# Counting sort of a graph kernel: a fourth of the one-hots on GpSimd, the comparisons shared with ScalarE, the scatters moved into later stages

## The chip, the cores and the metric

The kernel runs on one core of one Trainium2 chip. The time is device time of one launch, in microseconds (us), the median of three runs. Engines are named as in the profile: PE (TensorE), DVE (VectorE), ACT (ScalarE), POOL (GpSimd), SP (SyncE, which here only issues DMAs).

## What is computed

Four graph layers in a row on 50,000 nodes with 64 channels and 25,000 edges, each with a layer norm in front and its input added behind. The last one is a truncated series of a sparse operator, and its segment sums run over the source nodes, though the edges come sorted by destination:

```python
x = x + _L0_gnn_ref(h, edge_index, ...)   # mean of messages per node
x = x + _L1_gnn_ref(h, edge_index, ...)   # degree-normalised sum
x = x + _L2_gnn_ref(h, edge_index, ...)   # attention
x = x + _L3_gnn_ref(h, src, dst, edge_weight, t)
# in L3, 4 times 20 terms:
segment_sum(edge_w[:, None] * v[edge_dst], edge_src, num_segments=n)
```

So the kernel first sorts the edges by source. The sorted list is read only in the last stage.

## The kernel before

`program` (L2580) runs the stages one after the other, with a barrier of all engines and a clearing of the stage's semaphores between them: prepare, plan_items, sort_by_source, first_norm, then edge_sums and node_update for layers 0 and 1, attention_sums, node_update for layer 2, and diffuse. Within a stage each engine runs its own list of instructions, written out by hand, and waits on semaphores; an engine that waits holds up all that stands behind it in its list, and so does the DMA queue of SP and of POOL.

**The sort** (L1751 to L2021) is a counting sort. The key of an edge is its source node, split into a lane (one of 128) and a tile (one of 392). The edges are 200 blocks of 128, one edge a partition, taken in 50 sets of four blocks.

*First sweep* (L1882 to L1893, L1978 to L1988). For each set DVE makes one-hots: one tensor_tensor for the lanes of all four blocks (L1884, 128x512) and a tensor_scalar for the tiles of each (L1888, 128x392). PE multiplies lane one-hot by tile one-hot into a histogram in PSUM, four matmuls a set (L1986). The one-hots of the first 30 sets (KEPT) stay in SBUF; the other 20 go to a ring of two buffers, so from set 32 on DVE waits until set g-2 has been counted (`set_counted`).

*Between the sweeps* DVE turns the histogram into the start of each node's part of the list (L1900 to L1916).

*Second sweep.* For each set of 512 edges:

- SP loads two rows, spread over all partitions: the set's keys (`key_row`, L1828) and lanes (`lane_row`, L1829), two sets ahead, as soon as set g-2 has been compared by DVE and measured by ACT.
- ACT turns the lanes into a transposed one-hot with two activations, `measure` (L1957, Square) and `turn_lanes` (L1964, Relu), and copies the starts to bf16 (`start_hi`, L1973). `measure` is issued two sets ahead.
- DVE makes the low part of the starts (`start_lo`, L1945), remakes the one-hots of the sets that were not kept (from set 30 on), and compares each edge's key with those ahead of it: `compare` (L1918), four scalar_tensor_tensor of 128, 256, 384 and 512 columns with an accumulator, one per block, against the row of keys times a mask.
- PE adds the set's counts to the starts (L1999 to L2002) and spreads the starts to the edges (L2010, L2011).
- DVE picks each edge's start (`pick`, L1931, four a set), and adds the edges ahead to get its place (`place`, L1935).
- POOL then scatters the set's four blocks of records into `list0` in DRAM, 128 records of 16 bytes each: one indirect DMA per block, 200 in all (L2019). At its end it waits for all of them.

The wait that lets the starts go round is short in code:

```python
pick(g)
if g + 1 < SETS:
    v.wait_ge(hi_ready, g + 2)
    nc.vector.tensor_tensor(start_lo[1 - g % 2][:, :], ...).then_inc(lo_ready, 1)
    compare(g + 1)
```

**first_norm** (L449 to L667) has no work for POOL. **node_update** (L1704 to L1717 for POOL) runs 14 rounds of 28 tiles in layers 0 and 1; in layer 0 POOL has one product per round (L1712), which waits for the round's loads and for DVE's `inv_count`, and PE waits for it. In both layers POOL's rounds are a hardware loop.

Of the kernel before, what the change touches and what calls it, by code (L numbers as in the profile page):

```python
# [20 lines left out]
P = 128  # L21
# [427 lines left out]
def first_norm(nc, net):  # L449
# [5 lines left out]
    with ExitStack() as ctx:  # L455
# [37 lines left out]

        with nc.Block() as block:
# [128 lines left out]
            def _(act):  # L623
# [43 lines left out]
                step(None, at(0, LAST))  # L667

# [471 lines left out]
def node_update(nc, net, layer, sums=None):  # L1140
# [19 lines left out]
    with ExitStack() as ctx:  # L1160
# [63 lines left out]

        def summed(number, columns=slice(0, C)):

            return sums[:, bass.ds(G * number, G), columns]
# [13 lines left out]
        with nc.Block() as block:  # L1241
# [463 lines left out]
            def _(pool):  # L1705
                if layer < 2:
                    with pool.Fori(0, SUPER // 2) as t:
                        for s in range(2):
                            pool.wait_ge(loaded[s], 16 * in_loads * (t + 1))
                            if layer == 0:  # L1710
                                pool.wait_ge(deg_ready, 2 * t + s + 1)
                                nc.gpsimd.tensor_tensor(Z[s][:, :, C:P], summed(2 * t + s),  # L1712
                                                        inv_count[s][:, :].unsqueeze(2).to_broadcast([P, G, C]), ALU.mult).then_inc(z_ready, 1)
                            else:
                                nc.gpsimd.tensor_tensor(A[s][:, :, :], summed(2 * t + s), Z[s][:, :, C:C + 1].to_broadcast([P, G, C]), ALU.mult)
                                pool.drain()
                                nc.gpsimd.tensor_tensor(A[s][:, :, :], A[s][:, :, :], Z[s][:, :, 0:C], ALU.add).then_inc(z_ready, 1)  # L1717
# [33 lines left out]
def sort_by_source(nc, net):  # L1751
    with ExitStack() as ctx:
# [7 lines left out]
        def sem(name):  # L1760
# [13 lines left out]
        rec = sb("rec", [P, BLOCKS, 4], I32)  # L1774
        place = sb("place", [P, BLOCKS], I32)
# [10 lines left out]
        equal = [sb(f"equal{q}", [P, (q + 1) * P], BF16) for q in range(SET)]  # L1786
# [19 lines left out]
                 "filled", "cleared", "measured", "lane_ready", "hi_ready", "lo_ready", "summed", "found", "ranked", "compared", "placed",  # L1806
                 "scattered", "pool_turn", "pe_turn")
        (loaded, made, hot, set_counted, node_counted, node_summed, below_ready, node_ends_ready, node_ends_stored,
         filled, cleared, measured, lane_ready, hi_ready, lo_ready, summed, found, ranked, compared, placed,
         scattered, pool_turn, pe_turn) = map(sem, names)  # L1810
        row_loaded = [sem(f"row_loaded{s}") for s in range(2)]
        N_LOADS = 8

# [5 lines left out]
        with nc.Block() as block:  # L1819
            @block.sync  # L1820
            def _(sp):
# [36 lines left out]
                for g in range(2, SETS):  # L1858
                    sp.wait_ge(compared, g - 1)
                    sp.wait_ge(measured, g - 1)  # L1860
                    load_rows(g)
# [784 lines left out]
```

## Time and profile before

| what | value |
|---|---|
| median of 3 runs | 5067.32 us (5066.86 to 5072.46) |
| the profiled execution | 5073.71 us, its span 5071.9 us |
| busy over the span | PE 3166.0, DVE 2682.8, ACT 1032.5, POOL 2865.8 us |
| the sort, by its windows | about 82 to 486 us of the span |
| mean granted TensorE clock | 0.594 |

The span runs from the first to the last instruction that was profiled; the rest of the execution's time lies around it. Times within the trace are us from the start of the span. A row of a group of instructions gives busy time and the mean duration of one (in ns) before the bar, and behind it the engine's idle time ahead of them with what ended it. A row of a timeline gives start and duration. An instruction's duration can overlap the next one's on the same engine, so the cost of one in a row of them is read from start to start.

### The profile page before, as it was taken

How to read it: one execution, taken by the hardware profiler on the slowest of the kernel's cores; microseconds unless marked ns; L12 is line 12 of the kernel's file. 1: busy time of each engine (PE TensorE's matmuls, PEld its weight loads, DVE VectorE, ACT ScalarE, POOL GpSimd, SP SyncE). 2: the span in 40 equal slices, each digit the busy share in tenths (PEclk: the TensorE clock that was granted, in tenths of full speed). 3: DMA queues.
4: the chain of work that ended last, by engine and by line, in shares of the span. 5: the costliest groups of instructions: out<-in, count | busy, mean ns of one | idle time of the engine just before them, and what ended most of it. 6: DMA issues, size and time to landing. Idle time of an engine off the chain costs nothing. (4 is left out here: it accounts for less than half of the span.)

```text
span 5071.9 us, 57187 instructions
## 1 busy us (share of the span) xinstructions
PE 3166.0 (62%) x11864; PEld 1974.8 (39%) x11864; DVE 2682.8 (53%) x6366; ACT 1032.5 (20%) x1952; POOL 2865.8 (57%) x2538
## 2 busy tenths in 40 slices
PE   2664735555699688775777647777726666555434
PEld 1221524444577577553222225555512222222113
DVE  5997731111255332265777727778755555444323
ACT  0232421111122111121222213333312222111100
POOL 0374038888311486133777768777507777787641
PEclk7776565555555555555555555555558888676665
DMA  4322631111256211153222242433311111233215
GB/s 163 128 75 67 250 142 22 22 22 22 58 147 162 66 24 20 67 211 136 41 42 42 40 68 55 100 82 84 76 56 36 37 37 37 28 31 29 24 15 104
DMA packets 337013, 363.38 MB, mean 72 GB/s; under 512 B 236964, under 2 KB 268846, under 8 KB 336864
## 3 DMA queue, kind: packets, MB, share of 16 engines
q1 hardware_dynamic: 222752, 262.44, 15.9%
q0 software_dynamic: 94096, 80.75, 12.6%
q10 hardware_dynamic: 20016, 18.41, 1.1%
q8 instruction: 68, 1.11, 0.1%
q14 instruction: 81, 0.66, 0.0%
HBM read 188.07 MB, written 188.35 MB: 74 GB/s over the span
## 5 line engine op out<-in xcount | busy, mean ns | idle before, releaser
L843 PE MATMUL e_ps<-e_msg,e_hot 128*128 x2408 | 565.5, 423 | 381.5 <-POOL e_msg L754 293.8
L843 PEld LDWEIGHTS e_ps<-e_msg,e_hot 128*128 128x128 f32 x2408 | 533.0, 329 | 460.3 <-issue 456.3
L1733 POOL DMA_INDIRECT u_a<-attended,dst_end x392 | 486.5, 1241 | 146.2 <-issue 116.1
L2364 PE MATMUL d_pl<-d_hot,d_fields 128*65 128x512 f32 x712 | 483.3, 844 | 0.0
L815 DVE TENSOR_TENSOR e_ps<-e_ps,e_before 128x65 f32<-128x65 f32 (+1 forms) x172 | 40.0, 233 | 815.1 <-PE e_ps L843 815.1
L735 POOL DMA_INDIRECT e_msg<-from_src,e_src x200 | 200.6, 1003 | 287.5 <-DMA e_first<-lot_first 233.0
L2019 POOL DMA_INDIRECT list<-s_rec,s_place x200 | 200.3, 1001 | 272.6 <-DVE s_place L1935 217.4
L2308 POOL DMA_INDIRECT flows<-d_out,d_end x160 | 264.6, 1654 | 107.1 <-issue 102.0
L2295 POOL DMA_INDIRECT d_near<-term,d_rec x196 | 189.7, 968 | 156.9 <-DMA d_rec<-list 97.5
L938 POOL DMA_INDIRECT a_ends<-h,a_src x200 | 216.1, 1080 | 103.2 <-issue 55.5
L1425 ACT ACTIVATE u_zt<-u_pt 128x256 f32<-128x256 f32 (+1 forms) x392 | 162.8, 431 | 488.4 <-PE u_pt L1325 488.0
L740 POOL DMA_INDIRECT e_msg<-h1d,e_src x200 | 202.1, 1010 | 102.9 <-issue 54.8
L737 POOL DMA_INDIRECT e_near<-from_dst,e_dst x200 | 219.5, 1097 | 61.0 <-issue 61.0
L1331 PE MATMUL u_po<-bias_parts,ones 3*128 3x256 bf16 x392 | 148.1, 378 | 166.0 <-ACT u_zt L1425 78.4
L788 ACT ACTIVATE sums<-e_ps 128x455 f32 (+1 forms) x172 | 94.0, 547 | 771.6 <-DVE e_ps L815 771.6
L2303 POOL DMA_INDIRECT flows<-d_out,d_end x196 | 206.2, 1052 | 67.9 <-issue 57.9
L2364 PEld LDWEIGHTS d_pl<-d_hot,d_fields 128*65 128x65 f32 x712 | 135.4, 204 | 277.8 <-issue 277.8
L2356 PE MATMUL d_pr<-ident,d_scan 65*128 65x65 f32 x356 | 62.8, 320 | 271.7 <-DVE d_scan L2474 271.7
L938 POOL DMA_INDIRECT a_ends<-h,a_dst x200 | 192.3, 962 | 66.2 <-issue 66.2
L2295 POOL DMA_INDIRECT d_near<-terms,d_rec_idx x168 | 163.0, 971 | 106.1 <-DMA d_rec_w<-list_w 57.3
L1712 POOL TENSOR_TENSOR u_z<-sums,u_inv_count 128x1792 f32<-128x1792 f32 x14 | 44.6, 3188 | 297.4 <-DVE u_inv_count L1561 253.8
L2345 PE MATMUL d_pc<-d_liveb,d_before 128*128 128x4 bf16 x89 | 14.7, 165 | 310.0 <-DVE d_prod L2451 310.0
(369 smaller groups left out, 7781.4 us busy)
## 6 DMA issues: line engine op xcount, KB each, us to landing
u_z<-h SPq DMA_DIRECT2D x28, 896.0 KB, 6.1
x<-sums SPq DMA_DIRECT2D x28, 896.0 KB, 7.8
u_x<-x SPq DMA_DIRECT2D x28, 896.0 KB, 7.5
terms<-s_zeros SPq DMA_DIRECT2D x16, 812.5 KB
s_key_row<-src_key SPq DMA_DIRECT2D x50, 256.0 KB, 2.9
h1d<-u_h SPq DMA_DIRECT2D x14, 910.0 KB, 9.3
u_z<-h1d SPq DMA_DIRECT2D x14, 910.0 KB, 4.5
term<-u_h SPq DMA_DIRECT2D x14, 910.0 KB, 3.7
```

The lines of the kernel that those rows point to most:

```text
L735: pool.indirect_dma_start(msg[:, b, 0:C], None, net.from_src[:, :], bass.IndirectOffsetOnAxis(ap=src[:, b:b + 1], axis=0)).then_inc(gather ...
L737: pool.indirect_dma_start(near[c % 3][:, j, :], None, net.from_dst[:, :], bass.IndirectOffsetOnAxis(ap=dst[:, b:b + 1], axis=0)).then_inc( ...
L740: pool.indirect_dma_start(msg[:, b, :], None, net.h1d[:, :], bass.IndirectOffsetOnAxis(ap=src[:, b:b + 1], axis=0)).then_inc(gathered[c % ...
L843: last = nc.tensor.matmul(to, hot[s][:, q, :], rows, start=False, stop=q == LOT - 1)
L938: pool.indirect_dma_start(ends[s][:, j, half * C:(half + 1) * C], None, net.h2[:, :], bass.IndirectOffsetOnAxis(ap=rows, axis=0)).then_inc ...
L1425: nc.scalar.activation(zt[b][:, :], pt[b][:, 0:TURNS * P], ACT.Copy).then_inc(zt_ready, 1)
L1733: pool.indirect_dma_start(A[s][:, j, :], None, net.attended[:, :], bass.IndirectOffsetOnAxis(ap=net.dst_end[:, tile:tile + 1], axis=0)).th ...
L2019: pool.indirect_dma_start(net.lists0[:, :], bass.IndirectOffsetOnAxis(ap=place[:, t:t + 1], axis=0), rec[:, t, :], None).then_inc(scattere ...
L2295: pool.indirect_dma_start(near[s][:, j, :], None, table[:, :], bass.IndirectOffsetOnAxis(ap=row, axis=0)).then_inc(gathered[s], 16)
L2303: pool.indirect_dma_start(net.flows[:, :], bass.IndirectOffsetOnAxis(ap=end[s][:, j:j + 1], axis=0), out[s][:, j, 0:C], None, bounds_check ...
L2308: pool.indirect_dma_start(net.flows[:, :], bass.IndirectOffsetOnAxis(ap=end[s][:, j:j + 1], axis=0), out[s][:, j, 0:C], None, bounds_check ...
L2364: last = nc.tensor.matmul(pl[0:WEIGHT + 1, :], fields[:, j, :], hot[:, j, :], start=j == 0, stop=j == J - 1)
```

## The change

- The two tiles `rec` (the records) and `place` are allocated in `program`, so that they live until layer 1's node update has ended. The sort's POOL no longer scatters.
- The first 100 scatters are issued by POOL in first_norm, which also waits for them there; the other 100 in layer 0's node update, eight or nine behind each of the first 12 products, waited for at the end. POOL's loop is written out for both layers.
- First sweep: POOL makes the one-hots of sets 3, 7, ..., 47 (12 sets), with eight tensor_scalars a set (four of 128 columns for the lanes, four of 392 for the tiles). DVE makes the other 38. PE still counts the sets in order.
- Second sweep: POOL remakes the one-hots of sets 30 to 49 (`rebuilt`) in the ring of two buffers; set g waits until set g-2 has been ranked.
- `compare` on DVE keeps only the 128 columns of an edge's own block. The blocks ahead of it in the set go to ACT: `part` takes the square of the difference of keys (three activations of 128, 256 and 384 columns), `match` takes relu(1 - square) with an accumulator (three more). DVE adds the two counts.
- SP's load of the next rows also waits for `matched`. The low part of the next starts moves from behind `pick` into it, behind its first block.

The diff, cut:

```diff
+        @block.gpsimd
+        def _(pool):
+            for b in range(BLOCKS // 2):
+                pool.indirect_dma_start(net.lists0[:, :], bass.IndirectOffsetOnAxis(ap=net.place[:, b:b + 1], axis=0),
+                                        net.rec[:, b, :], None).then_inc(list_scattered, 16)
+            pool.wait_ge(list_scattered, 16 * (BLOCKS // 2))
...
         @block.gpsimd
...
-                with pool.Fori(0, SUPER // 2) as t:
-                    for s in range(2):
-                        pool.wait_ge(loaded[s], 16 * in_loads * (t + 1))
-                        if layer == 0:
-                            pool.wait_ge(deg_ready, 2 * t + s + 1)
-                            nc.gpsimd.tensor_tensor(Z[s][:, :, C:P], summed(2 * t + s),
-                                                    inv_count[s][:, :].unsqueeze(2).to_broadcast([P, G, C]), ALU.mult).then_inc(z_ready, 1)
-                        else:
-                            nc.gpsimd.tensor_tensor(A[s][:, :, :], summed(2 * t + s), Z[s][:, :, C:C + 1].to_broadcast([P, G, C]), ALU.mult)
-                            pool.drain()
-                            nc.gpsimd.tensor_tensor(A[s][:, :, :], A[s][:, :, :], Z[s][:, :, 0:C], ALU.add).then_inc(z_ready, 1)
+                first_block, blocks = BLOCKS // 2, (BLOCKS // 2 if layer == 0 else 0)
+                busy = SUPER - 2
+                for number in range(SUPER):
+                    s = number % 2
+                    pool.wait_ge(loaded[s], 16 * in_loads * (number // 2 + 1))
+                    if layer == 0:
+                        pool.wait_ge(deg_ready, number + 1)
+                        nc.gpsimd.tensor_tensor(Z[s][:, :, C:P], summed(number),
+                                                inv_count[s][:, :].unsqueeze(2).to_broadcast([P, G, C]), ALU.mult).then_inc(z_ready, 1)
+                    else:
+                        nc.gpsimd.tensor_tensor(A[s][:, :, :], summed(number), Z[s][:, :, C:C + 1].to_broadcast([P, G, C]), ALU.mult)
+                        pool.drain()
+                        nc.gpsimd.tensor_tensor(A[s][:, :, :], A[s][:, :, :], Z[s][:, :, 0:C], ALU.add).then_inc(z_ready, 1)
+                    for b in range(first_block + blocks * min(number, busy) // busy, first_block + blocks * min(number + 1, busy) // busy):
+                        pool.indirect_dma_start(net.lists0[:, :], bass.IndirectOffsetOnAxis(ap=net.place[:, b:b + 1], axis=0),
+                                                net.rec[:, b, :], None).then_inc(list_scattered, 16)
+                if layer == 0:
+                    pool.wait_ge(list_scattered, 16 * blocks)
...
-    rec = sb("rec", [P, BLOCKS, 4], I32)
-    place = sb("place", [P, BLOCKS], I32)
+    rec, place = net.rec, net.place
...
-    equal = [sb(f"equal{q}", [P, (q + 1) * P], BF16) for q in range(SET)]
+    equal = [sb(f"equal{q}", [P, P], BF16) for q in range(SET)]
+    apart = [sb(f"apart{q}", [P, q * P], BF16) for q in range(1, SET)]
+    same = [sb(f"same{q}", [P, q * P], BF16) for q in range(1, SET)]
+    ahead_full = [sb(f"ahead_full{s}", [P, SET]) for s in range(2)]
...
+    def of_pool(g):
+        return g % 4 == 3
...
             for g in range(2, SETS):
                 sp.wait_ge(compared, g - 1)
                 sp.wait_ge(measured, g - 1)
+                sp.wait_ge(matched, g - 1)
                 load_rows(g)
...
+            for s in range(2):
+                nc.vector.memset(ahead_full[s][:, :], 0.0)
             v.drain()
...
             for g in range(SETS):
+                if of_pool(g):
+                    continue
...
-            nc.vector.scalar_tensor_tensor(key[:, :], lane_of[:, :], float(TILES), tile_of[:, :], ALU.mult, ALU.add)
+            nc.vector.scalar_tensor_tensor(key[:, :], lane_of[:, :], float(TILES), tile_of[:, :], ALU.mult, ALU.add).then_inc(made, 1)
...
                 for q in range(SET):
-                    t, wide = SET * g + q, (q + 1) * P
-                    last = nc.vector.scalar_tensor_tensor(equal[q][:, :], key_row[s][:, 0:wide], key[:, t:t + 1], earlier[:, (SET * P - wide):SET * P],
+                    t = SET * g + q
+                    last = nc.vector.scalar_tensor_tensor(equal[q][:, :], key_row[s][:, q * P:(q + 1) * P], key[:, t:t + 1], earlier[:, (SET - 1) * P:SET * P],
                                                           ALU.is_equal, ALU.mult, accum_out=ahead[s][:, q:q + 1])
                 last.then_inc(compared, 1)
...
                     nc.vector.tensor_tensor_reduce(out=picked[q][:, :], in0=starts_of[q][:, 0:TILES], in1=to_tile[:, q, :],
                                                    scale=1.0, scalar=0.0, op0=ALU.mult, op1=ALU.add,
                                                    accum_out=rank[s][:, q:q + 1]).then_inc(ranked, 1)
+                    if q == 0 and g + 1 < SETS:
+                        v.wait_ge(hi_ready, g + 2)
+                        nc.vector.tensor_tensor(start_lo[1 - s][:, :], counts[1 - s][:, 0:TILES], start_hi[1 - s][:, :], ALU.subtract).then_inc(lo_ready, 1)
+                v.wait_ge(compared, g + 1)
+                v.wait_ge(matched, g + 1)
+                nc.vector.tensor_tensor(ahead[s][:, :], ahead[s][:, :], ahead_full[s][:, :], ALU.add)
                 v.drain()
                 nc.vector.scalar_tensor_tensor(place[:, SET * g:SET * (g + 1)], rank[s][:, :], 1.0, ahead[s][:, :], ALU.add, ALU.add).then_inc(placed, 1)
             compare(0)
             for g in range(SETS):
-                if g + 1 < SETS:
-                    if g + 1 >= KEPT:
-                        v.wait_ge(summed, g)
-                        one_hots(g + 1)
+                if g >= KEPT:
+                    v.wait_ge(rebuilt, g - KEPT + 1)
                 pick(g)
                 if g + 1 < SETS:
-                    v.wait_ge(hi_ready, g + 2)
-                    nc.vector.tensor_tensor(start_lo[1 - g % 2][:, :], counts[1 - g % 2][:, 0:TILES], start_hi[1 - g % 2][:, :], ALU.subtract).then_inc(lo_ready, 1)
...
+            def part(g):
+                s = g % 2
+                act.wait_ge(row_loaded[s], 32 * (g // 2 + 1) + (16 if s == 0 else 0))
+                if g > 0:
+                    act.wait_ge(matched, g)
+                for q in range(1, SET):
+                    t = SET * g + q
+                    last = nc.scalar.activation(apart[q - 1][:, :], key_row[s][:, 0:q * P], ACT.Square, bias=key[:, t:t + 1], scale=-1.0)
+                last.then_inc(parted, 1)
+            def match(g):
+                s = g % 2
+                act.wait_ge(parted, g + 1)
+                if g > 0:
+                    act.wait_ge(matched, g)
+                if g > 1:
+                    act.wait_ge(placed, g - 1)
+                for q in range(1, SET):
+                    last = nc.scalar.activation(same[q - 1][:, :], apart[q - 1][:, :], ACT.Relu, bias=one[:, :], scale=-1.0,
+                                                accum_out=ahead_full[s][:, q:q + 1])
+                last.then_inc(matched, 1)
...
+            act.wait_ge(made, 4)
+            part(0)
+            match(0)
             for g in range(SETS - 1):
...
                 turn_lanes(g + 1)
+                part(g + 1)
                 if g + 2 < SETS:
                     measure(g + 2)
+                match(g + 1)
...
             for g in range(SETS):
...
-                pe.wait_ge(hot, g + 1)
+                if of_pool(g):
+                    pe.wait_ge(pool_hot, g // 4 + 1)
+                else:
+                    pe.wait_ge(hot, g - (g + 1) // 4 + 1)
                 for q in range(SET):
...
                 if g + 1 < SETS:
                     if g >= KEPT:
-                        pe.wait_ge(hot, SETS + g - KEPT + 1)
+                        pe.wait_ge(rebuilt, g - KEPT + 1)
                     pe.sem_inc(pe_turn, 1)
...
         @block.gpsimd
...
-            for g in range(SETS):
-                pool.wait_ge(placed, g + 1)
-                pool.sem_inc(pool_turn, 1)
-                for t in range(SET * g, SET * (g + 1)):
-                    pool.indirect_dma_start(net.lists0[:, :], bass.IndirectOffsetOnAxis(ap=place[:, t:t + 1], axis=0),
-                                            rec[:, t, :], None).then_inc(scattered, 16)
-            pool.wait_ge(scattered, 16 * BLOCKS)
+            pool.wait_ge(loaded, N_LOADS * 16)
+            def one_hots(g, made_hot):
+                to_lane, to_tile = hots_of(g)
+                for q in range(SET):
+                    t = SET * g + q
+                    nc.gpsimd.tensor_scalar(to_lane[:, q, :], iota[:, 0:P], lane_of[:, t:t + 1], None, ALU.is_equal)
+                    last = nc.gpsimd.tensor_scalar(to_tile[:, q, :], iota[:, :], tile_of[:, t:t + 1], None, ALU.is_equal)
+                last.then_inc(made_hot, 1)
+            for g in range(3, SETS, 4):
+                if g >= KEPT + 2:
+                    pool.wait_ge(set_counted, g - 1)
+                one_hots(g, pool_hot)
+            pool.wait_ge(set_counted, SETS)
+            for g in range(KEPT, SETS):
+                if g >= KEPT + 2:
+                    pool.wait_ge(summed, g - 1)
+                    pool.wait_ge(ranked, SET * (g - 1))
+                one_hots(g, rebuilt)
...
-    sort_by_source(nc, net)
-    first_norm(nc, net)
-    for layer in range(2):
-        with nc.sbuf_tensor(f"sums{layer}", [P, PLACES, C + 1 - layer], F32) as sums:
-            edge_sums(nc, net, layer, sums)
-            node_update(nc, net, layer, sums)
+    with nc.sbuf_tensor("rec", [P, BLOCKS, 4], I32) as net.rec, nc.sbuf_tensor("place", [P, BLOCKS], I32) as net.place:
+        sort_by_source(nc, net)
+        first_norm(nc, net)
+        for layer in range(2):
+            with nc.sbuf_tensor(f"sums{layer}", [P, PLACES, C + 1 - layer], F32) as sums:
+                edge_sums(nc, net, layer, sums)
+                node_update(nc, net, layer, sums)
```

## Rows read from the trace of the kernel before

**Rows 1.** Windows: stretch, us; busy (count) of PE PEld DVE ACT POOL; PEclk, DMA, GB/s.
```profile
82.00:180.00 98.00, 63.67 (x200) 19.56 (x200) 97.61 (x255) 0.66 (x2) 0.00 (x0) 0.65 0.72 287
...
185.00:337.00 152.00, 94.13 (x420) 44.78 (x418) 139.28 (x546) 52.92 (x90) 111.49 (x113) 0.85 0.32 81
...
337.00:467.00 130.00, 77.73 (x274) 33.74 (x274) 127.66 (x455) 33.99 (x56) 83.99 (x83) 0.70 0.21 56
...
480.00:700.00 220.00, 147.20 (x980) 106.05 (x980) 153.22 (x182) 95.98 (x225) 0.00 (x0) 0.62 0.61 234
```

**Rows 2.** Timeline of DVE, first sweep: start us, duration us, engine, line, operation.
```profile
84.33 0.68 DVE L1884 TENSOR_TENSOR s_kept_lane<-s_lane_of,s_iota 128x512 bf16<-128x512 f32 x1
84.94 1.42 DVE L1888 TENSOR_SCALAR s_kept_tile<-s_iota,s_tile_of 128x392 bf16<-128x392 f32 x4
86.27 0.68 DVE L1884 TENSOR_TENSOR s_kept_lane<-s_lane_of,s_iota 128x512 bf16<-128x512 f32 x1
```

**Rows 3.** Timeline of PE, end of the first sweep.
```profile
177.36 1.48 PE L1986 MATMUL s_histogram<-s_ring_tile,s_ring_lane 128*128 128x392 bf16 x4 [0.45 <-DVE s_ring_tile L1888]
```

**Rows 4.** Timeline of DVE, one kept set of the second sweep.
```profile
256.03 0.56 DVE L1945 TENSOR_TENSOR s_start_lo<-s_counts,s_start_hi 128x392 bf16<-128x392 f32 x1
256.50 0.34 DVE L1923 SCALAR_TENSOR_TENSOR s_equal<-s_key_row,s_key,s_earlier 128x128 bf16<-128x128 f32 x1
256.77 0.08 DVE L1923 DVE_READ_ACCUMULATOR s_equal<-s_key_row,s_key,s_earlier 128x1 f32 x1
...
258.39 0.56 DVE L1931 CUSTOM_DVE_ANT_0 s_picked<-s_starts_of,s_kept_tile 128x392 bf16<-128x392 f32 x1
...
260.60 0.56 DVE L1945 TENSOR_TENSOR s_start_lo<-s_counts,s_start_hi 128x392 bf16<-128x392 f32 x1
```

**Rows 5.** Timeline of DVE, the places of sets 0, 30 and 49.
```profile
190.12 0.16 DVE L1935 SCALAR_TENSOR_TENSOR s_place<-s_rank,s_ahead 128x4 int32<-128x4 f32 x1
...
343.28 0.16 DVE L1935 SCALAR_TENSOR_TENSOR s_place<-s_rank,s_ahead 128x4 int32<-128x4 f32 x1
...
466.92 0.16 DVE L1935 SCALAR_TENSOR_TENSOR s_place<-s_rank,s_ahead 128x4 int32<-128x4 f32 x1
```

**Rows 6.** Groups of ACT by line and shape: busy us, mean ns, idle before and its end.
```profile
L1957 ACT ACTIVATE s_distance<-s_lane_row,s_minus_lane 128x512 bf16<-128x512 bf16 x48 | 34.6, 722 | 136.9 <-DMA s_lane_row<-src_lane 136.9
...
L1440 ACT ACTIVATE u_rstd<-u_rstd,eps 128x28 f32<-128x28 f32 x70 | 20.9, 315 | 185.8 <-DVE u_rstd L1529 185.7
```

**Rows 7.** DMA issues (KB each, median us to landing), then timelines of SP and ACT.
```profile
s_lane_row<-src_lane SPq DMA_DIRECT2D x48, 128.0 KB, 3.3
...
258.50 0.32 SPq L1828 DMA_DIRECT2D s_key_row<-src_key  x1
...
262.33 0.72 ACT L1957 ACTIVATE s_distance<-s_lane_row,s_minus_lane 128x512 bf16<-128x512 bf16 x1 [3.30 <-DMA s_lane_row<-src_lane]
```

**Rows 8.** Timelines of POOL and SP at the end of the sort.
```profile
472.36 0.96 POOL L2019 DMA_INDIRECT list<-s_rec,s_place  x1 [0.30 <-issue]
...
486.35 0.81 SPq L498 DMA_DIRECT2D n_x<-in_x  x2
```

**Rows 9.** Groups of POOL: its only TENSOR_SCALAR.
```profile
L754 POOL TENSOR_SCALAR e_msg<-e_msg 128x256 f32<-128x256 f32 x50 | 43.0, 860 | 0.0
```

**Rows 10.** Timeline of DVE and POOL in layer 1's edge sums: two meetings.
```profile
1742.62 1.08 DVE L809 TENSOR_TENSOR e_hot<-e_lane,e_numbers 128x896 f32<-128x896 f32 x1
1742.63 1.54 POOL L759 TENSOR_TENSOR e_msg<-e_msg 128x256 f32<-128x256 f32 x1
...
1760.12 0.63 POOL L759 TENSOR_TENSOR e_msg<-e_msg 128x256 f32<-128x256 f32 x1
1760.20 1.51 DVE L809 TENSOR_TENSOR e_hot<-e_lane,e_numbers 128x896 f32<-128x896 f32 x1
```

**Rows 11.** Timeline of POOL, layer 0's node update; the scatters' group by line.
```profile
1404.17 3.19 POOL L1712 TENSOR_TENSOR u_z<-sums,u_inv_count 128x1792 f32<-128x1792 f32 x1 [18.97 <-DVE u_inv_count L1561]
...
L2019 POOL DMA_INDIRECT list<-s_rec,s_place x200 | 200.3, 1001 | 272.6 <-DVE s_place L1935 217.4 <-issue 55.2
```

More of the change, by code:

```diff
@@ L492, in four @@
             return tile[:, i * J:(i + 1) * J, :].rearrange("p (r h) c -> p r h c", h=2)
+        list_scattered = sem("list_scattered")
         with nc.Block() as block:
@@ L1223, in node_update @@
         in_loads = 2 if layer < 2 else 1
+        if layer == 0:
+            list_scattered = sem("list_scattered")
         def summed(number, columns=slice(0, C)):
@@ L1718, in _ @@
+                    if layer == 0:
+                        pool.wait_ge(list_scattered, 16 * blocks)
                 else:
@@ L1805, in sort_by_source @@
         names = ("loaded", "made", "hot", "set_counted", "node_counted", "node_summed", "below_ready", "node_ends_ready", "node_ends_stored",
-                 "filled", "cleared", "measured", "lane_ready", "hi_ready", "lo_ready", "summed", "found", "ranked", "compared", "placed",
-                 "scattered", "pool_turn", "pe_turn")
+                 "filled", "cleared", "measured", "lane_ready", "hi_ready", "lo_ready", "summed", "found", "ranked", "compared", "placed", "pool_hot", "rebuilt",
+                 "parted", "matched", "pe_turn")
         (loaded, made, hot, set_counted, node_counted, node_summed, below_ready, node_ends_ready, node_ends_stored,
-         filled, cleared, measured, lane_ready, hi_ready, lo_ready, summed, found, ranked, compared, placed,
-         scattered, pool_turn, pe_turn) = map(sem, names)
+         filled, cleared, measured, lane_ready, hi_ready, lo_ready, summed, found, ranked, compared, placed, pool_hot, rebuilt,
+         parted, matched, pe_turn) = map(sem, names)
         row_loaded = [sem(f"row_loaded{s}") for s in range(2)]
         N_LOADS = 8
+        def of_pool(g):
+            return g % 4 == 3
         def hots_of(g):
```

## Prediction

> **What bounds the kernel now.** I read the windows by stage first [rows 1]. The sort is two sweeps over 50 sets of 512 edges. In both DVE is busy nearly throughout: 97.6 of 98 us in the first sweep, 139.3 of 152 and 127.7 of 130 in the second. POOL does nothing in the first sweep and nothing in the first norm (480 to 700 us), so there is room for work off DVE's path.
>
> The timelines of DVE give its price per set. First sweep: 1.94 us from one set's lane one-hot to the next, 0.61 of it the tensor_tensor and 0.33 each of four tensor_scalars [rows 2]; 50 sets make the 97 us. PE counts a set in 1.48 us [rows 3]. Second sweep, kept sets: 4.57 us at best, of which the four comparisons take 1.89 (256.50 to 258.39) and the first alone 0.27 [rows 4]. From the first place at 190.1 to that of set 30 at 343.3 the mean is 153.2 / 30 = 5.1 us; the rest, up to 466.9, where DVE also remakes the one-hots, takes 123.7 us or 6.5 a set [rows 5]. So DVE sets the end of the sort, and the question is what each engine that takes its work costs per set.
>
> ACT is half idle here: 136.9 us of its idle time ends when a row of lanes lands [rows 6]. From the issue of the row loads to the ACT instruction that reads them is 3.83 us (258.50 to 262.33); the median landing of the second load alone is 3.3 us [rows 7]. Today nobody waits for that, because SP issues the loads as soon as DVE has compared.
>
> **The change, part by part.** The median of three runs is 5067.3 us; the profiled execution took 5073.7, its span 5071.9. I add differences to the median.
>
> *Scatters out of the sort.* The 200 scatters lie beside DVE today, except those of the last sets: POOL starts the last one at 472.36, 5.4 us after the last place at 466.92, and the next stage's first load goes out at 486.35 [rows 5, 8]. So 19.4 us lie between the last place and the next stage. POOL's six tail scatters, their landing and whatever POOL settles after them go; the semaphore clearing stays. Bounds: 6.4 us gained (up to the last scatter's end, 473.32) and, if only some 4 us remain, 15. I take 13, near the upper end, since all of this stretch after the place waits for POOL. First norm's POOL is empty [rows 1]: 100 scatters of 1.0 us with 0.3 between take 130 of its 220 us. In layer 0's node update POOL idles 18.97 us ahead of each product [rows 11]; eight or nine scatters take at most 11.7, so the product is not late. Nothing charged; if that cover were gone, each round would pay up to 11.7 us, 14 rounds.
>
> *First sweep.* DVE makes 38 sets, POOL 12, in eight tensor_scalars each. The only POOL tensor_scalar in the trace takes 0.86 us for 256 elements [rows 9]. The new ones have 128 and 392, together 520, so a pair costs what two of that row do, however it splits into fixed and per-element parts: 1.74; a set is four pairs, 6.95 us. Does DVE go on at 1.94 meanwhile? Rows say no. With DVE's two-input tensor_tensor first, POOL's op took 1.54 instead of 0.63; with POOL first, DVE's took 1.51 instead of 1.08 [rows 10]. The second gets on only when the first is nearly done: DVE lost 0.43 of POOL's remaining 0.55, so some 0.12 to 0.15 of each POOL op is free. No row shows DVE's tensor_scalar against POOL. Ends: it excludes POOL as well, or not at all. I take exclusion: it moves 392 elements in 0.33 us where the tensor_tensor takes 0.61 for 512 [rows 2], so it is fed by more than the tensor_tensor's one element at a time.
> The Trainium skill, "SBUF — State Buffer", section "Who interferes with whom", says that DVE and GpSimd take turns on one pair of ports, whole instructions at a time, and that tensor_scalar in a two-port mode is among the takers. By it the sum is the dearer one below, without it the cheaper one.
>
> Counted out with exclusion: up to set 30 DVE has 24 sets, 46.6 us, and POOL seven (3 to 27), 48.7; they add, less 56 x 0.14 = 7.8: 87.5 us. Set 31 on POOL: 7. After that the ring of two buffers ties them: POOL's set 35 waits for 33 counted, 33 (DVE) for 31 counted, so a round of four sets is 1.48 + 1.94 + 1.48 + 6.95, and 1.5 lost to one DVE set inside: 13.4, four rounds 53.6. The last set: 4.9. Sum 153 against 97: **+56**. Without exclusion POOL alone is the path: 8 x 6.95 + 4 x 11.85 + 4.9 = 108: +11.
>
> *Between the sweeps* POOL remakes sets 30 and 31 while DVE makes the starts; a few of DVE's operations there are blocked: +2 (0 to 4).
>
> *Second sweep, kept sets.* DVE's comparisons shrink from 1.89 to 4 x 0.27 = 1.08, and one small add with its drain is new (0.25): 4.0 us. But DVE's place now waits for ACT's matched, and so does SP's next pair of row loads, past which nothing can be issued. That closes a loop: match(g) ends, SP loads rows g+2, ACT's measure(g+2) waits for them with match(g+1) queued behind it. Its length: 3.83 for the loads [rows 7]; measure 0.72; three activations of 128, 256 and 384 columns, by 0.315 at 28 columns and 0.722 at 512 [rows 6] 0.40 + 0.51 + 0.61 = 1.52; three accumulator reads, which no ACT row shows, by DVE's 0.08 [rows 4] 0.25. Some 0.1 overlaps: **6.2 us a set**. Ends: 5.6 (loads at 3.5, reads free) and 7.0 (reads at 0.3). To set 30: 30 x 6.2 = 186 against 153: **+33**.
>
> *Second sweep, remade sets.* POOL has two ready; 18 sets of 6.95, lengthened by DVE's two-input comparisons (four of 0.27, partly in the free 0.14s): 7.6. POOL starts set 32 after set 30 is picked, then 18 x 7.6 + 5 for the last pick = 142 against 124: **+18**. This is above 6.2, so POOL sets the pace. Without exclusion 18 x 6.95 + 5: +6.
>
> Sum: 56 + 2 + 33 + 18 - 13 = **+96, 5163 us**.
>
> **Rivals.** (A) The forecast, 0.52.
> (B) DVE and POOL hardly meet in the one-hots: +11 + 33 + 6 - 13 = +37, 5104. For it: no row has the tensor_scalar pair. Against: both meetings shown [rows 10]. 0.20.
> (C) The other side. POOL's tensor_scalar is as quick as its 0.63 row for a two-input operation [rows 10]: a pair of 520 elements is 1.27 us and a set 5.1, less than the three DVE sets (5.8) beside it; that is the point from which DVE again sets the first sweep, if the two do not exclude each other. First sweep 46.6 + 4 x 10.0 + 4.9 = 91.5: -5. Second sweep at the loop's lower end, 49 x 5.6 = 274 against 277: -3. With -14 at the end: **-22, 5045**. Against: [rows 9] and [rows 10] both have to mislead. 0.14.
> The Trainium skill, "GPSIMD Engine Reference", section "Engine selection", calls GpSimd's one-input operations roughly line-rate, which speaks for C; the 0.86 us for 256 elements does not agree [rows 9].
> (D) POOL's comparison with a per-partition scalar is dearer than a maximum with a constant [rows 9]: at 9 us a set, first sweep 46.6 + 63 - 8 + 9 + 4 x 15.4 + 5 = 177 (+80), remade sets 18 x 9.7 + 5 (+56), kept +33, -13: +156, 5223. 0.09.
> (E) Between B and C (POOL quick, loop at 6.0): -5 + 20 - 13, no change that can be told: 0.05. That the change doesn't do what it says, the scatters staying on the path, POOL's idle time speaks against [rows 1, 11]; it gets no chance of its own.
>
> **How the numbers follow.** The likeliest case gives 5163. The range reaches from C's 5045 to D's 5225, leaving out half of C and of D and little else. What a measurement of this kernel can tell from no change is about 0.2%, 10 us. Faster: C, 0.14; within 0.2%: E, 0.05; slower: A, B and D, 0.81.
>
> **What would show it.** First sweep: its last histogram matmul at some 235 us instead of 180; POOL's tensor_scalar at 0.86 alone and longer beside DVE's; DVE's no longer 0.33 apart. Kept sets: places 6.2 us apart; ACT's measure idle ahead of it until the lanes land, and DVE's add waiting for ACT. Remade sets: 7.6 apart, PE waiting for POOL. Next stage's first load some 6 us after the last place. First norm and node update as long as before. It is wrong if POOL makes a set in under 5.8 us beside DVE, or if the places of kept sets come closer than 5.1.

## The result, and the profile after

The changed kernel takes 5145.15 us (median; 5134.59 to 5149.77), the kernel before 5067.02 beside it: a ratio of 1.0154, interval [1.0143, 1.0164], slower by 78 us. The profiled execution took 5148.75 us, its span 5147.0, which is 75.1 more than that of before.

Where the 75 us lie is read from the places of sets 0, 30 and 49 and the next stage's first load, as in [rows 5, 8]. Timelines of DVE and of SP in the changed kernel (start us, duration us):

```profile
230.68 0.45 DVE L1970 SCALAR_TENSOR_TENSOR place<-s_rank,s_ahead 128x4 int32<-128x4 f32 x1
...
413.01 0.16 DVE L1970 SCALAR_TENSOR_TENSOR place<-s_rank,s_ahead 128x4 int32<-128x4 f32 x1
...
546.42 0.16 DVE L1970 SCALAR_TENSOR_TENSOR place<-s_rank,s_ahead 128x4 int32<-128x4 f32 x1
...
550.99 0.81 SPq L500 DMA_DIRECT2D n_x<-in_x  x2
```

| stretch | before, us | after, us | difference | predicted |
|---|---|---|---|---|
| to the first place | 190.1 | 230.7 | +40.6 | +58 |
| kept sets, place 0 to 30 | 153.2 | 182.3 | +29.2 | +33 |
| remade sets, place 30 to 49 | 123.6 | 133.4 | +9.8 | +18 |
| last place to the next stage's load | 19.4 | 4.6 | -14.9 | -13 |
| first norm | 215.8 | 224.6 | +8.8 | 0 |
| all later stages | 4369.8 | 4371.4 | +1.6 | 0 |

The first two differences make most of it. Windows of the changed kernel, columns as in [rows 1]; the stretches are the first sweep up to GpSimd's last kept set, the rest of that sweep, kept sets, remade sets, first norm; behind it stands the first norm of the kernel before:

```profile
82.00:154.00 72.00, 34.45 (x109) 13.80 (x110) 63.91 (x120) 0.00 (x0) 71.13 (x57) 0.63 0.98 391
154.00:220.00 66.00, 30.95 (x93) 10.74 (x92) 33.05 (x75) 1.53 (x3) 40.30 (x40) 0.54 0.00 0
...
231.00:413.00 182.00, 105.37 (x421) 48.18 (x419) 116.30 (x570) 130.97 (x360) 4.46 (x5) 0.79 0.22 65
413.00:546.40 133.40, 75.87 (x257) 32.50 (x254) 81.53 (x360) 81.26 (x222) 131.17 (x144) 0.69 0.19 52
551.00:775.60 224.60, 160.36 (x980) 114.84 (x980) 153.79 (x182) 96.64 (x225) 116.81 (x100) 0.55 0.62 230
```

```profile
486.30:702.10 215.80, 147.20 (x980) 106.05 (x980) 153.22 (x182) 95.98 (x225) 0.00 (x0) 0.63 0.62 238
```

Against [rows 1], DVE is no longer busy throughout in any stretch of the sort: 116 of 182 us in the kept sets, 82 of 133 in the remade ones. POOL is, in the first 72 us and in the remade sets; in the kept sets no engine is, which points to a wait that goes round from one engine to the next.

**First sweep.** Timelines of DVE, then of POOL, in the same few us:

```profile
98.83 0.67 DVE L1911 TENSOR_TENSOR s_kept_lane<-s_lane_of,s_iota 128x512 bf16<-128x512 f32 x1
99.42 2.14 DVE L1915 TENSOR_SCALAR s_kept_tile<-s_iota,s_tile_of 128x392 bf16<-128x392 f32 x4
101.48 0.67 DVE L1911 TENSOR_TENSOR s_kept_lane<-s_lane_of,s_iota 128x512 bf16<-128x512 f32 x1
...
98.67 1.34 POOL L2082 TENSOR_SCALAR s_kept_lane<-s_iota,s_lane_of 128x128 bf16<-128x128 f32 x1
99.99 1.35 POOL L2083 TENSOR_SCALAR s_kept_tile<-s_iota,s_tile_of 128x392 bf16<-128x392 f32 x1
101.33 1.34 POOL L2082 TENSOR_SCALAR s_kept_lane<-s_iota,s_lane_of 128x128 bf16<-128x128 f32 x1
```

The two engines have fallen into step. A set of DVE's takes 2.65 us from one tensor_tensor to the next (1.94 in [rows 2]); the tensor_tensor is as long as before, the four tensor_scalars together have gone from 1.42 to 2.14. POOL's instructions start 1.33 us apart, whether they write 128 columns or 392. In the second sweep, where DVE's work is other, the same lines of POOL run so (timeline):

```profile
440.48 0.60 POOL L2082 TENSOR_SCALAR s_ring_lane<-s_iota,s_lane_of 128x128 bf16<-128x128 f32 x1
441.06 1.26 POOL L2083 TENSOR_SCALAR s_ring_tile<-s_iota,s_tile_of 128x392 bf16<-128x392 f32 x1
442.29 0.60 POOL L2082 TENSOR_SCALAR s_ring_lane<-s_iota,s_lane_of 128x128 bf16<-128x128 f32 x1
```

A pair is 1.81 us there (440.48 to 442.29) and a set 7.26; beside DVE's one-hots a set is 10.6 (eight instructions 1.33 us apart). It is not the sweep that makes the difference: from 148 to 154 us, while DVE waits for PE, POOL's instructions take 0.60 and 1.26 us in the first sweep too. Who waits for this is in PE's groups by line and shape (idle before, and what ended it):

```profile
L2047 PE MATMUL s_histogram<-s_kept_tile,s_kept_lane 128*128 128x392 bf16 x120 | 37.2, 487 | 37.8 <-POOL s_kept_tile L2083 30.1 <-DVE s_kept_tile L1915 7.7
...
L2047 PE MATMUL s_histogram<-s_ring_tile,s_ring_lane 128*128 128x392 bf16 x80 | 28.3, 521 | 35.0 <-POOL s_ring_tile L2083 29.2 <-DVE s_ring_tile L1915 5.9
```

**Kept sets.** ACT's groups by line and shape from 60 to 551 us, then DVE's:

```profile
L1988 ACT ACTIVATE s_distance<-s_lane_row,s_minus_lane 128x512 bf16<-128x512 bf16 x50 | 35.8, 719 | 247.4 <-DVE s_minus_lane L1923 189.9 <-DMA s_lane_row<-src_lane 57.5
...
L2015 ACT ACTIVATION_READ_ACCUMULATOR s_same<-s_apart,s_one 128x1 f32 x150 | 28.0, 187 | 0.0
```

```profile
L1965 DVE TENSOR_TENSOR s_start_lo<-s_counts,s_start_hi 128x392 bf16<-128x392 f32 x49 | 27.7, 565 | 63.6 <-ACT s_start_hi L2029 63.6
```

One turn of the round, timelines of SP and ACT:

```profile
295.22 0.32 SPq L1852 DMA_DIRECT2D s_key_row<-src_key  x1
...
301.07 0.32 SPq L1852 DMA_DIRECT2D s_key_row<-src_key  x1
...
296.03 1.29 ACT L2004 ACTIVATE s_apart<-s_key_row,s_key 128x128 bf16<-128x128 f32 x3
298.79 0.72 ACT L1988 ACTIVATE s_distance<-s_lane_row,s_minus_lane 128x512 bf16<-128x512 bf16 x1 [1.47 <-DMA s_lane_row<-src_lane]
299.42 0.38 ACT L2015 ACTIVATE s_same<-s_apart,s_one 128x128 bf16<-128x128 bf16 x1
```

SP's loads go out when a set's matches have ended; the next measure waits 1.47 us for them, the next matches stand behind that measure, and 5.85 us after the first loads the next ones go out. The wait for lanes is in ACT's row; what DVE waits for is not the counts but ACT's `start_hi`, which stands behind the matches in ACT's list.

### The profile page after: what moved, and what is told of

It reads as the page before. It is cut to its first block and busy times, and to the rows that moved or that the text cites. A ratio compares the mean times of both kernels' runs of the same rounds, so it can differ in the third digit from the quotient of the medians.

```text
span 5147.0 us, 57859 instructions
## 1 busy us (share of the span) xinstructions
PE 3186.9 (62%) x11864; PEld 1987.4 (39%) x11864; DVE 2622.3 (51%) x6258; ACT 1164.8 (23%) x2402; POOL 3168.2 (62%) x2794
## 5 line engine op out<-in xcount | busy, mean ns | idle before, releaser
L947 POOL DMA_INDIRECT a_ends<-h,a_src x200 | 216.5, 1082 | 103.8 <-issue 58.8
L2368 POOL DMA_INDIRECT d_near<-terms,d_rec_idx x168 | 163.7, 974 | 113.5 <-DMA d_rec_w<-list_w 64.7
L1448 ACT ACTIVATE u_sq<-u_xc 128x1792 f32<-128x1792 f32 x70 | 118.8, 1697 | 354.4 <-DVE u_xc L1537 354.4
L818 DVE TENSOR_TENSOR e_hot<-e_lane,e_numbers 128x896 f32<-128x896 f32 x174 | 191.7, 1103 | 7.5 <-DMA e_first<-lot_first 7.1
```

Of the source, the lines that this page charges most:

```text
L818: nc.vector.tensor_tensor(hot[s][:, :, :], lane[:, LOT * g:LOT * (g + 1)].unsqueeze(2).to_broadcast([P, LOT, P]), numbers[:, :].unsqueeze( ...
L947: pool.indirect_dma_start(ends[s][:, j, half * C:(half + 1) * C], None, net.h2[:, :], bass.IndirectOffsetOnAxis(ap=rows, axis=0)).then_inc ...
L2368: pool.indirect_dma_start(near[s][:, j, :], None, table[:, :], bass.IndirectOffsetOnAxis(ap=row, axis=0)).then_inc(gathered[s], 16)
```

## The experiments

All were run beside the kernel before on the same chip; ratios are to it. The edits are cut, and stand against the changed kernel or the run that is named.

**1. All first-sweep one-hots on DVE.** PE waits for DVE's sets alone, as before the change; POOL only remakes.

```diff
 for g in range(SETS):
-    if of_pool(g):
-        continue
...
-for g in range(3, SETS, 4):
-    ...
-    one_hots(g, pool_hot)
```

> VectorE makes all 50 sets of one-hots in the first sweep again; GpSimd only remakes the 20 sets in the second. Theory (the shared one-hots are what lengthens the first sweep: VectorE and GpSimd hold each other up and TensorE waits for GpSimd's ring sets): set 0 is placed near 190 us as before instead of 231, and the whole is about 40 us below the changed kernel, near 5105. Rival (the 40 us come from elsewhere in that stretch, say from the compares that ScalarE and VectorE do ahead of the first set): the first place stays above 210 us and the gain is under 20. Under both the kept sets (182 us) and the remade ones (133 us) keep their lengths.

5091.09 us, ratio 1.0046 [1.0030, 1.0063]. Set 0 is placed at 192.7 us. Windows of the first sweep, kept and remade sets:

```profile
82.00:182.00 100.00, 68.94 (x202) 20.62 (x202) 98.46 (x258) 1.05 (x2) 0.04 (x1) 0.59 0.71 285
192.70:376.10 183.40, 107.07 (x423) 48.62 (x421) 116.63 (x571) 131.28 (x360) 5.12 (x6) 0.78 0.22 65
376.10:509.20 133.10, 76.27 (x255) 31.95 (x253) 81.05 (x360) 81.42 (x222) 130.60 (x144) 0.68 0.18 51
```

38.0 us come back before the first place, as the theory has it, and the other two stretches keep their lengths. The median gained 54 us, the profiled span 51.9. Of the 14 beyond the first place, 5.7 are in the first norm (218.9 us); the rest is the last stage, which happened to be 11.9 us shorter here, less small losses in between. No kernel here touches the last stage, and it lasted 1285 to 1301 us in the profiles of this study, so gains under some 15 us are read from the sort's own stretch, not from the whole.

**2. Spare one-hots on POOL.** Run 1, and POOL makes twelve sets into tiles that nothing reads.

```diff
+for g in range(3, SETS, 4):
+    pool.drain()
+    for q in range(SET):
+        t = SET * g + q
+        nc.gpsimd.tensor_scalar(spare_lane[:, q, :], iota[:, 0:P], lane_of[:, t:t + 1], None, ALU.is_equal)
+        nc.gpsimd.tensor_scalar(spare_tile[:, q, :], iota[:, :], tile_of[:, t:t + 1], None, ALU.is_equal)
```

> As the first run (VectorE makes all 50 sets in the first sweep), and GpSimd makes twelve sets besides, into spare tiles that nothing reads: no engine waits for GpSimd. Theory (the engines hold each other up at their common access to the memory): VectorE's sets fall into step with GpSimd's, four of VectorE's to one of GpSimd's 10.6 us as in the changed kernel, and the last histogram matmul comes at about 213 us instead of 182; the whole is about 30 us above the first run. Rival (it is TensorE's waits for GpSimd's ring sets that cost, not the access): the last matmul stays near 182 us and the time at that of the first run. The output is that of the first run under both.

5133.09 us, ratio 1.0127 [1.0110, 1.0144]; its last set is counted at 216.7 us, against 181.7 in run 1. Timelines of DVE and of POOL:

```profile
150.32 2.14 DVE L1914 TENSOR_SCALAR s_kept_tile<-s_iota,s_tile_of 128x392 bf16<-128x392 f32 x4
152.38 0.67 DVE L1910 TENSOR_TENSOR s_kept_lane<-s_lane_of,s_iota 128x512 bf16<-128x512 f32 x1
...
150.88 1.36 POOL L2084 TENSOR_SCALAR s_spare_tile<-s_iota,s_tile_of 128x392 bf16<-128x392 f32 x1
152.22 1.34 POOL L2083 TENSOR_SCALAR s_spare_lane<-s_iota,s_lane_of 128x128 bf16<-128x128 f32 x1
```

Nobody waits for these sets of POOL's, and DVE's set is 2.66 us from start to start again (149.72 to 152.38 for the tensor_tensors). So the engines hold each other up by themselves; the rival, PE's waits alone, falls. In the changed kernel the two together made the first 31 sets in 71.4 us, 2.30 a set, where DVE alone needs 1.94.

**3. Rows released after `part`.** SP waits for the last reader of the key row, not for the matches.

```diff
-    sp.wait_ge(matched, g - 1)
+    sp.wait_ge(parted, g - 1)
```

> SyncE loads the rows of set g+2 when ScalarE's squared differences of set g are done (its last reader of the key row), not when its matches are done. Theory (the kept sets turn in the ring match, row load, measure, match, whose load has to land inside each set): the wait of measure for lane_row (57 us over 48 sets) goes, a kept set falls from 6.1 to about 4.9 us, which is ScalarE's own sum, and the 30 kept sets get about 35 us shorter. Rival (ScalarE's instructions alone or VectorE's are what takes 6 us): the wait moves to another line and the kept sets lose less than 6 us in all. The remade sets, bound by GpSimd, stay near 133 us under both.

5104.50 us, ratio 1.0084 [1.0058, 1.0109]. Windows of kept and remade sets, then ACT's group from 231 to 515 us:

```profile
231.60:380.80 149.20, 91.68 (x425) 44.38 (x424) 115.83 (x570) 130.81 (x361) 4.78 (x5) 0.87 0.27 80
380.80:514.60 133.80, 72.85 (x253) 31.70 (x250) 82.19 (x360) 80.91 (x222) 131.40 (x144) 0.70 0.18 51
```

```profile
L1988 ACT ACTIVATE s_distance<-s_lane_row,s_minus_lane 128x512 bf16<-128x512 bf16 x48 | 34.4, 717 | 21.7 <-DMA s_lane_row<-src_lane 21.0
```

One word takes 33 us off the kept sets (4.97 us each), which are now shorter than before the change. The wait for lanes was forecast to go; it fell from 57.5 to 21.0 us. Run 8 takes up the rest.

**4. DVE remakes the ring's sets,** two sets ahead, behind `pick`; POOL keeps its twelve of the first sweep.

```diff
-    if g >= KEPT:
-        v.wait_ge(rebuilt, g - KEPT + 1)
     pick(g)
+    if KEPT <= g + 2 < SETS:
+        one_hots(g + 2)
```

> VectorE remakes the ring's 20 sets in the second sweep, two sets ahead of their use; GpSimd only makes its twelve in the first sweep. Theory (the remade sets take what GpSimd takes for its eight compares, 7.3 us): their period falls to that of the larger of VectorE's set with a remake (3.4 + 2.1 us) and the ring over the row load (6.1 us), and the 20 sets go from 133 to about 120 us; the first sweep stays at 231 us. Rival (a remade set is held by TensorE or the row load and GpSimd is busy only beside it): the 20 sets stay within 4 us of 133.

5107.19 us, ratio 1.0078 [1.0053, 1.0103]. Window of the remade sets:

```profile
412.10:526.10 114.00, 65.25 (x256) 29.17 (x254) 106.76 (x450) 80.49 (x222) 0.00 (x0) 0.75 0.20 60
```

133 us have become 114 (some 120 forecast), with sets 6.0 us apart, the pace of the kept sets. So POOL's 7.26 us was the bound there; the rival falls.

**5. No scatters in the first norm.** The first 100 go into layer 1's node update.

```diff
-first_block, blocks = BLOCKS // 2, (BLOCKS // 2 if layer == 0 else 0)
+first_block, blocks = (1 - layer) * BLOCKS // 2, BLOCKS // 2
```

> The first 100 scatters leave the first norm and go into the second layer's node update. Theory A (the scatters, by their transfers or by GpSimd's writing of descriptors, slow the first norm): it goes back from 225 to about 216 us, and the second node update may take some us more. Theory B (TensorE comes into the first norm with a lower granted clock because of what ran before it): it stays near 225 us, with a granted clock near 0.55 as in the changed kernel.

5182.97 us, ratio 1.0231 [1.0207, 1.0256]. Window of the first norm, then PE's group in layer 1's node update:

```profile
549.30:765.60 216.30, 147.26 (x980) 105.87 (x980) 153.31 (x182) 96.03 (x225) 0.00 (x0) 0.63 0.61 238
```

```profile
L1328 PE MATMUL u_pt<-ident,u_a 128*128 128x128 f32 x176 | 52.9, 418 | 34.3 <-POOL u_a L1722 34.3
```

The first norm is back at 216 us and 0.63: theory A for that stage. But layer 1's edge sums and update took 714 us, 47 more than in the changed kernel: POOL has two products of 3.25 and 3.65 us a round there besides the scatters, and PE's wait for the second goes from 1.8 to 34.3 us in the stretch of the row above. The same scatters, eight or nine a round, cost nothing in layer 0's update of the changed kernel, where POOL's one product waits for DVE: from the first `h1d` store to the first gather of the next edge sums it takes 294.0 us, 294.8 before.

**6 to 9. Toward a version that beats both.** Run 6: all of POOL's one-hots taken away (the edits of runs 1 and 4), with run 3's release.

```diff
-for g in range(KEPT, SETS):
-    ...
-    one_hots(g, rebuilt)
```

> GpSimd makes no one-hots at all: VectorE makes the first sweep's 50 sets and remakes the 20, two sets ahead; SyncE loads rows after ScalarE's squared differences; scatters and shared compares as in the changed kernel. If the three terms add (40, 33, and a remade set at VectorE's 5.5 us instead of 7.3): first place at 192 us, kept sets 149, remade ones 110, tail 5, so the first norm starts near 456 us (before 486, changed 551) and the whole is near 5045, below both kernels. If VectorE's sum is larger than its instructions show, or SyncE's loads bind again, the remade sets stay above 120 and the whole is near 5060.

Run 7: the same, but POOL remakes the odd sets of the ring.

```diff
-for g in range(KEPT, SETS):
+for g in range(KEPT + 1, SETS, 2):
```

> As the run before, but GpSimd remakes the odd sets of the ring and VectorE the even ones. If the two meet little in the second sweep, two sets take two of ScalarE's 4.9 us and the 20 remade ones take near 98 us: the first norm starts near 445 us, the whole near 5035. If they hold each other up as in the first sweep (1.34 us for each of GpSimd's instructions, 10.6 us a set), two sets take 11 us and the 20 take 110 or more, no better than VectorE alone.

Run 8: run 6, with the matches ahead of the measure.

```diff
     part(g + 1)
+    match(g + 1)
     if g + 2 < SETS:
         measure(g + 2)
-    match(g + 1)
```

> The kernel without GpSimd's one-hots (the sixth run), with one order changed on ScalarE: the matches of set g+1 come before the measure of set g+2, so they don't stand behind its row load. If ScalarE's remaining wait for lane_row (17.5 us in 28 kept sets of the sixth run) is what is left over its instructions, the kept sets fall from 151 to about 135 us (4.4 a set); if the alternation 4.3, 5.4 us comes from elsewhere, they stay near 150. The remade sets (110 us, VectorE busy nearly throughout) stay under both.

Run 9: run 8, with a smaller share for ACT, in `part` and in `match`; the second block's 256 columns are compared on DVE.

```diff
-    for q in range(1, SET):
+    for q in range(2, SET):
```

> The same, and ScalarE's share of the compares is smaller: the block with one full neighbour (128 columns) goes back to VectorE, which takes 0.85 us off ScalarE's set (0.39 + 0.39 + 0.19, pipelined) and adds 0.1 to VectorE's. If ScalarE's own sum bounds the kept sets, they take 3.6 to 3.9 us each, 110 to 120 us for the 30, and the whole lands near 5015; if the row load or VectorE bounds them, they stay above 128 us.

Run 6 took 5046.17 us, ratio 0.9954 [0.9936, 0.9972]; run 7 5055.08, 0.9973 [0.9962, 0.9983]; run 8 5031.92, 0.9925 [0.9908, 0.9941]; run 9 5031.72, 0.9917 [0.9901, 0.9934]. Windows of kept and remade sets, one fence for each in this order (of run 7 the remade ones):

```profile
191.80:342.70 150.90, 94.30 (x427) 45.20 (x426) 119.11 (x581) 130.74 (x360) 0.00 (x0) 0.86 0.27 79
342.70:452.90 110.20, 61.34 (x253) 27.84 (x250) 106.32 (x450) 80.50 (x222) 0.00 (x0) 0.81 0.21 62
```

```profile
342.80:465.70 122.90, 62.52 (x257) 29.15 (x254) 100.86 (x405) 80.47 (x222) 69.37 (x72) 0.76 0.19 55
```

```profile
191.40:328.20 136.80, 82.86 (x426) 41.70 (x424) 118.72 (x581) 132.75 (x362) 0.00 (x0) 0.94 0.29 87
328.20:435.30 107.10, 58.21 (x253) 27.19 (x250) 105.54 (x451) 80.89 (x216) 0.00 (x0) 0.84 0.22 64
```

```profile
192.10:324.70 132.60, 82.43 (x425) 41.54 (x424) 121.87 (x580) 114.05 (x270) 0.00 (x0) 0.94 0.31 89
324.70:434.30 109.60, 63.51 (x253) 28.62 (x250) 108.04 (x450) 68.69 (x162) 0.00 (x0) 0.78 0.21 63
```

In run 6 the terms add: 191.8 us to the first place, 150.9, 110.2. Run 7 takes 122.9 us for the remade sets, within its second forecast (110 or more) but not for the reason that this gave, contention: POOL's instructions take 0.65 and 1.31 us on the mean, not 1.34 each. The ring is what holds it, as POOL may start set g only when set g-2 has been ranked. Its timeline in run 7:

```profile
442.72 0.63 POOL L2079 TENSOR_SCALAR s_ring_lane<-s_iota,s_lane_of 128x128 bf16<-128x128 f32 x1 [5.69 <-DVE s_rank L1955]
...
456.12 0.63 POOL L2079 TENSOR_SCALAR s_ring_lane<-s_iota,s_lane_of 128x128 bf16<-128x128 f32 x1 [5.69 <-DVE s_rank L1955]
```

POOL's 7.7 us and the 5.69 it waits follow one another, 13.4 for two sets. In run 8 the kept sets fall to 136.8 us with ACT busy for 132.75 of them: its own sum is the bound. In run 9 ACT's sum shrinks by 19 us (0.62 a set, not 0.85) and the kept sets by 4 only, not to 110 to 120: the measure waits for lanes again, 14.0 us in 28 sets against 2.1 in run 8, and DVE is busy 92% of the time. Which of the two holds the set is not shown. The whole is that of run 8; these two are the fastest versions here, ahead of the kernel before and of the changed one.

**10. The scatters alone.** The kernel before, with its 200 scatters in the first norm and the first node update, and nothing else of the change.

```diff
-for g in range(SETS):
-    pool.wait_ge(placed, g + 1)
-    ...
```

> The kernel before with one part of the change alone: its 200 scatters leave the sort for the first norm and the first node update. Theory (the end of the sort loses its last scatters and GpSimd's end of block, and the later stages hide them): the first norm starts about 15 us earlier, at 471 us, and lasts 216 to 219 us, so the whole is 11 to 15 us below before. Rival (the first norm pays for them, as the changed kernel's 225 us suggests): it lasts 224 us and the gain is 6 us or less.

5048.49 us, ratio 0.9960 [0.9947, 0.9972]. Windows of kept and remade sets and of the first norm:

```profile
190.90:345.30 154.40, 95.43 (x420) 45.28 (x420) 141.26 (x551) 53.73 (x91) 0.00 (x0) 0.85 0.25 77
345.30:467.30 122.00, 72.72 (x260) 31.63 (x260) 119.75 (x433) 32.52 (x54) 0.00 (x0) 0.71 0.18 55
471.70:689.70 218.00, 149.24 (x980) 107.20 (x980) 153.53 (x182) 96.06 (x225) 116.17 (x100) 0.62 0.63 237
```

The next stage starts at 471.7 us, 14.6 earlier, and its first norm is 2.2 longer. This part of the change alone is worth as much as run 6; the rest of the change took that back some five times over.

**11. The changed kernel again,** for the first norm.

> The changed kernel as it is, a second profile of it, for the first norm, which took 225 us at a granted clock of 0.55 in its first profile and 216 to 222 in the others that have the same scatters in it. If something that the changed kernel does before it slows the first norm, it takes 223 us or more again; if that clock was this one execution's, it takes 217 to 222.

A single execution, 5155.0 us. Window of its first norm:

```profile
553.50:778.10 224.60, 160.96 (x980) 114.94 (x980) 153.75 (x182) 96.60 (x225) 116.46 (x100) 0.55 0.61 230
```

The length and the clock come again, so they are not one execution's alone. In the nine other kernels with these scatters (runs 1 to 4 and 6 to 10) the first norm took 216.5 to 222.2 us at 0.58 to 0.62. DVE's and ACT's sums do not move; the length goes with PE's granted clock, whose levels here are 1.2 and 2.4 GHz. That the scatters cost 8 us in the changed kernel is shown by run 5. Why the clock is lower beside them, and why less so in other kernels, stays open.

## Why the prediction came out as it did

The direction held, and so did the two holdups that make most of the loss, DVE and POOL in the one-hots and the round over SP's loads. The sum of +96 was 21 us above the +75 of the profile, and that it came so near is partly luck: the sort came out at +64.7, 31 us below the forecast, and 10 us in stages that had been charged with nothing brought the sum back. Point by point:

- **First sweep, too dear.** The step that failed is "some 0.12 to 0.15 of each POOL op is free". DVE's set (1.94 us alone) and POOL's pair (1.81 alone) take 2.65 us together, so 1.10 us of the pair run beside DVE, 0.55 an instruction. Of the two ends that were named, full exclusion and none, neither holds. DVE's first 24 sets and POOL's first seven took 71.4 us (82.4 to 153.8), not 87.5. What followed was right: 66.1 us to the last count, 65.5 predicted, with rounds of 13.5 for 13.4. A set of POOL's alone is 7.26 us, not 6.95: a pair takes 1.81 from start to start, not 1.74.
  The Trainium skill, "SBUF — State Buffer", section "Who interferes with whom", has the two engines take turns for whole instructions. In kind the trace agrees (run 2), in size it does not, and the measurement decides: full turns would make 3.75 us, not 2.65.
- **Between the sweeps** the cost was +0.8 us instead of +2.
- **Kept sets**, 6.08 us a set against 6.2: the round over SP's loads is shown by run 3. In the turn above, the loads take 3.57 us up to the measure (3.83 predicted), the measure 0.63 (0.72), and the matches with their reads up to the next load 1.65 (1.67). A read of the accumulator lasts 0.187 us, not 0.08, but the activation behind it starts after 0.09 (299.71 to 299.80), so its price was about right. That DVE's add would wait for ACT was wrong: it has no idle time before it; DVE waits ahead of `start_lo`, 63.6 us, since `start_hi` stands behind the matches. And ACT was not half idle before but some two thirds, 52.9 of 152 us busy [rows 1].
- **Remade sets, too dear.** 7.6 us a set was 7.29 (18 sets from 413.0 to 544.2), because DVE's comparisons hardly lengthen POOL's instructions there (a set alone is 7.26), and the end took 2.2 us, not 5. POOL as the bound is shown by run 4. The stretch before is 123.6 us by [rows 5], not 123.7.
- **End of the sort**, -14.9 for -13; run 10 shows it by itself. The trace of before has a DRAIN of POOL's of 7.16 us behind the last scatter (474.65 to 481.81), which the prediction had as "whatever POOL settles after them".
- **First norm: "nothing charged" failed.** The stage took 8.8 us more, in both profiles of the changed kernel. POOL being empty was taken as cover, but the price is not on POOL; run 5 gives it back.
- **Node update of layer 0**: its cover held. Run 5 shows what the missing cover costs in the next layer.
- **Rivals.** B falls with run 2, where only DVE and POOL meet; yet the first sweep's +40 lies between B's +11 and the forecast's +56. C needed 5.1 us a set and no contention; neither is there. D's 9 us a set alone was not reached (7.26), and the 10.6 beside DVE comes from the meeting.

## What to carry to other kernels

Before work goes from a full engine to an idle one, ask for the time of the two side by side, not for the idle one's alone: here twelve of 50 sets moved and the stretch grew by 40 us. When a new engine becomes a reader of a buffer, release the buffer at its last read, and put ahead in its list what others wait for: one word was worth 33 us, one exchange of two calls 14 more. Parts of a change carry opposite signs; the small one that only moved DMAs behind the end of a stage was the gain.

## What had not been expected of the hardware

- Beside DVE's one-hots a GpSimd tensor_scalar took 1.34 us for 128 columns and for 392; alone 0.60 and 1.26, where DVE starts one of 392 every 0.33 [rows 2]. Of DVE's set in step with it, two of the four tensor_scalars were lengthened (0.44, 0.43, 0.74 and 0.75 us in the set from 99.42) and the tensor_tensor was not (0.67); one that started just behind a POOL instruction, at 158.08, took 1.07.
- A ScalarE activation with an accumulator is followed by a read of its own of 0.187 us, 28 us of busy time for the 150 of the sort; from start to start each takes some 0.09.
- With 100 scatters beside it the first norm ran at a granted clock of 0.55 to 0.62, without them at 0.63, with the same instructions on PE.
